# Second attention: relative tiles of both kinds read in runs of 32

## The edit

For the three query groups of the second attention ScalarE now also writes the high half, and a copy of the low half, with height and width exchanged, into two further buffers (`turned`). The high one lies in `stage`, the low one in the memory of the projection weights, which is made larger by taking in the former tap buffers; the load of the second attention's projection weights therefore moves behind the placements of its queries and keys. Kind 0 reads the turned halves, and comes second. VectorE's reuse of the projected queries' buffers waits for the turned copies too. The first attention's relative tiles stay as they were.

```diff
+        wproj16 = wproj_memory[:, :].bitcast(F16)
+        turned = [piece(stage16, 0), piece(wproj16, 0)]
...
+        KINDS = {0: (0, 1), 2: (1, 0)}
+
+        def kind_and_index(l, m):
+
+            return KINDS[l][m // (SIDE // 4)], m % (SIDE // 4)
...
             sp.wait_ge(L[0]["x_done"], CH * NHALF)
-            load_proj(2, 1)
             for n, (t, g) in enumerate(PLAIN_UNITS[2]):
                 if n == CH:
                     place_rel_high(2)
                 place_high(2, t, g, n)
+            load_proj(2, 1)
             sp.wait_ge(L[2]["prep_read"], PREP_TILES[2])
...
                     for a, b in PRODUCTS:
-                        q = q16[l][b].rearrange("p g (h w) -> p g h w", w=SIDE)
-                        q = q[:, :, :, pos] if kind == 0 else q[:, :, pos, :]
+                        source = turned[b] if l == 2 and kind == 0 else q16[l][b]
+                        q = source.rearrange("p g (i s) -> p g i s", s=SIDE)
+                        q = q[:, :, :, pos] if l == 0 and kind == 0 else q[:, :, pos, :]
...
                 for m in range(REL_TILES):
                     n = REL_AT[l] + m
+                    if kind_and_index(l, m) == (0, 0):
+                        pe.wait_ge(turned_ready, 2 * CH)
                     pe.wait_ge(lay["prep_read"], max(n - 5, NHALF * CH))
...
+                def turn(dst, src):
+
+                    nc.scalar.activation(dst.rearrange("p (w h) -> p w h", h=SIDE),
+                                         src.rearrange("p (h w) -> p w h", w=SIDE), ACT.Copy)\
+                        .then_inc(turned_ready, 1)
+
+                def turn_low(g):
+
+                    act.wait_ge(lay["lo"], g + 1)
+                    turn(turned[1][:, g, :], q16[l][1][:, g, :])
+
                 for n, (t, g) in enumerate(PLAIN_UNITS[l]):
                     if l == 2 and n == CH:
+                        turn_low(CH - 1)
                         relative(l)
...
                     nc.scalar.activation(half_of(l, t, g, n, 0), src, ACT.Copy).then_inc(lay["hi"], 1)
+                    if l == 2 and n < CH:
+                        turn(turned[0][:, g, :], src)
+                        if n >= 1:
+                            turn_low(n - 1)
...
+                    if l == 2 and before and before[-1] < CH:
+                        dve.wait_ge(turned_ready, 2 * before[-1] if before[-1] else 1)
```

More of the change, by code:

```diff
@@ L98, in build @@
         arena = sb("arena", [P, CH * 3 * C + KT * P])
-        wproj_memory = sb("wproj", [P, PAD * PAD])
-        taps_memory = sb("taps_memory", [P, 2, PE_TAPS, P])
+        wproj_memory = sb("wproj", [P, PAD * PAD + 2 * PE_TAPS * P])
         qfull = sb("qfull", [P, CH, TOK])
@@ L158, in build @@
         pads = [m.rearrange("p (r c) -> p r c", c=PAD)
-                for m in (wproj_memory[:, :], ka_memory[:, GH * TOK + 2 * CH * TOK:].bitcast(F32))]
+                for m in (wproj_memory[:, 0:PAD * PAD], ka_memory[:, GH * TOK + 2 * CH * TOK:].bitcast(F32))]
         OUT_BANKS = (0, 1, 2, 3, 6, 7)
@@ L176, in build @@
         rstd = probs[:, 1, 2:4, :].rearrange("p h n -> p (h n)")
-        pe_taps = [vbias[:, 0:PE_TAPS * P].rearrange("p (i n) -> p i n", n=P),
-                   taps_memory[:, 0, :, :], taps_memory[:, 1, :, :]]
+        pe_taps = [m.rearrange("p (i n) -> p i n", n=P)
+                   for m in (vbias[:, 0:PE_TAPS * P], wproj_memory[:, PAD * PAD:PAD * PAD + PE_TAPS * P],
+                             wproj_memory[:, PAD * PAD + PE_TAPS * P:])]
         pooled = vgroup[:, :, :].rearrange("p t n -> p (t n)")
@@ L251, in build @@
         prepared = sem("prepared")
-        rel_done = sem("rel_done")
+        turned_ready = sem("turned_ready")
         out_written = sem("out_written")
@@ L422, in place_rel_high @@
             def place_rel_high(l):
-                for kind in range(2):
-                    sp.wait_ge(L[l]["rel_hi"], (kind + 1) * SIDE // 4)
+                for n, kind in enumerate(KINDS[l]):
+                    sp.wait_ge(L[l]["rel_hi"], (n + 1) * SIDE // 4)
                     place_rel(sp, l, kind, 0)
@@ L532, in place_rel_low @@
             def place_rel_low(l):
-                for kind in range(2):
-                    pool.wait_ge(L[l]["prep_read"], REL_AT[l] + (kind + 1) * SIDE // 4)
+                for n, kind in enumerate(KINDS[l]):
+                    pool.wait_ge(L[l]["prep_read"], REL_AT[l] + (n + 1) * SIDE // 4)
                     place_rel(pool, l, kind, 1)
@@ L763, in relative_tile @@
             def relative_tile(l, m, bank):
-                kind, i = m // (SIDE // 4), m % (SIDE // 4)
+                kind, i = kind_and_index(l, m)
                 for p in range(4):
```

## What the kernel has to compute

```python
qkv = (x.reshape(b, hw, c) @ qkv_w.T + qkv_b).reshape(b, hw, 3, nh, hd)
q, k, v = ...                                     # 12 heads, head size 32, 1024 tokens
attn = jnp.einsum('bqd,bkd->bqk', q * scale, k)
r_q = q.reshape(b * nh, h, w, hd)
rel_h = jnp.einsum('bhwc,hkc->bhwk', r_q, rh)
rel_w = jnp.einsum('bhwc,wkc->bhwk', r_q, rw)
attn = attn.reshape(b * nh, h, w, h, w) + rel_h[:, :, :, :, None] + rel_w[:, :, :, None, :]
attn = jax.nn.softmax(attn.reshape(b * nh, hw, hw), axis=-1)
out = jnp.einsum('bqk,bkd->bqd', attn, v)
```

## Baseline

| | |
|---|---|
| time before, median of 3 | 1057.23 us (1054.48 to 1059.75) |
| the profiled execution's own time | 1057.37 us |
| its span | 1055.6 us |
| TensorE matmul busy | 935.9 us (89%) |
| VectorE busy | 682.7 us (65%) |
| ScalarE busy | 441.6 us (42%) |
| GpSimd busy | 486.1 us (46%) |
| chain that ended last, by engine | PE 66%, DVE 21%, ACT 4%, SPq 3%, DMA 3%, issue 3% |
| mean granted clock | 0.932 |

### Its profile

How to read it: one execution, slowest core, us unless ns; L and a number is a source line. 1 busy time by engine, 2 the same in 40 slices (tenths; PEclk the granted TensorE clock), 3 DMA queues, 4 the chain that set the end, 5 groups by cost and what they waited for, 6 DMA issues and landing times.

```text
span 1055.6 us, 11967 instructions
## 1 busy us (share of the span) xinstructions
PE 935.9 (89%) x4786; PEld 356.8 (34%) x4786; DVE 682.7 (65%) x994; ACT 441.6 (42%) x493; POOL 486.1 (46%) x192
## 2 busy tenths in 40 slices
PE   3998685899999987997867899999997899999988
PEld 2345431233333224633533333333234332222223
DVE  4997656766666865226447776666636886767653
ACT  2464342155555540122220255555642215665571
POOL 0010002098888960000230289888940408777781
PEclk9999987599999998788988899999997989999999
DMA  6020442210000004000393000000020510000001
GB/s 209 1 70 21 60 68 65 81 41 12 3 10 11 11 11 153 1 0 0 90 139 71 8 1 12 12 3 10 13 78 22 146 35 1 12 9 5 11 18 64
DMA packets 33171, 41.84 MB, mean 40 GB/s; under 512 B 9600, under 2 KB 24272, under 8 KB 33116
## 3 DMA queue, kind: packets, MB, share of 16 engines
q1 hardware_dynamic: 29788, 33.21, 12.7%
q0 software_dynamic: 3328, 7.87, 4.1%
HBM read 14.79 MB, written 1.57 MB: 15 GB/s over the span
## 4 chain that ended last, share of the span: by engine, by line
PE 66%; DVE 21%; ACT 4%; SPq 3%; DMA 3%; issue 3%; DVEq 0%; ACTq 0%
PE banks L565 65%; DVE negmax_half L1343 6%; DVE probs L1315 5%; SPq L367 3%; DVE xn_o L1448 2%; DMA ka<-stage 2%; DVE xn_o L1468 1%; DMA average<-in_average 1%; ACT probs L1151 1%; DVE xn_o L1245 1%; DVE values L1402 1%; DMA qa<-rinv 1%; DVE stats L1485 1%; DVE probs L1313 1%; DVE values L1240 1%
## 5 line engine op out<-in xcount | busy, mean ns | idle before, releaser
L1343 DVE TENSOR_REDUCE negmax_half<-banks 128x1 f32<-128x512 f32 x576 | 374.3, 687 | 164.9 <-PE banks L565 162.6
L525 POOL TENSOR_TENSOR probs<-probs,arena 128x2048 f32<-128x2048 f32 x52 | 236.8, 4555 | 120.8 <-ACT arena L1151 114.4
L565 PE MATMUL banks<-ka,qa 96*128 96x512 f16 x576 | 232.1, 406 | 36.5 <-DVE negmax_half L1343 19.2
L565 PE MATMUL banks<-qa,ka 97*128 97x512 f16 x576 | 212.8, 387 | 2.8 <-ACT probs L1151 2.7
L1151 ACT ACTIVATE arena<-banks 128x1024 f32<-128x1024 f32 x136 | 137.8, 1024 | 95.9 <-PE banks L565 93.8
L565 PE MATMUL banks<-qb,kb 128*128 128x512 f16 x384 | 147.4, 384 | 0.0
L525 POOL TENSOR_TENSOR probs<-probs,stage 128x2048 f32<-128x2048 f32 x26 | 119.0, 4579 | 18.7 <-ACT stage L1151 15.2
L565 PEld LDWEIGHTS banks<-ka,qa 96*128 96x128 f16 x576 | 56.2, 99 | 190.3 <-DVE negmax_half L1343 139.1
L565 PE MATMUL banks<-xn_o,arena 128*128 128x512 f16 x378 | 96.9, 416 | 14.9 <-DVE xn_o L1245 14.1
L565 PEld LDWEIGHTS banks<-qa,ka 97*128 97x128 f16 x576 | 55.2, 99 | 133.7 <-ACT arena L1151 34.4
L1151 ACT ACTIVATE stage<-banks 128x1024 f32<-128x1024 f32 x64 | 65.2, 1025 | 43.1 <-PE banks L565 40.1
(11 more groups left out here) (178 smaller groups left out, 1014.7 us busy)
## 6 DMA issues: line engine op xcount, KB each, us to landing
qa<-rinv SPq DMA_DIRECT2D x15, 256.0 KB
probs<-in_wqkv SPq DMA_DIRECT2D x6, 576.0 KB, 5.6
ka<-stage SPq DMA_DIRECT2D x48, 64.0 KB, 2.2
qa<-in_wqkv SPq DMA_DIRECT2D x3, 576.0 KB, 8.9
wproj<-in_wproj SPq DMA_DIRECT2D x3, 576.0 KB, 3.9
ka<-in_onehot SPq DMA_DIRECT2D x12, 130.0 KB
x<-in_x SPq DMA_DIRECT2D x3, 512.0 KB, 4.3
kb<-in_onehot SPq DMA_DIRECT2D x12, 128.0 KB
```

Of the source, the lines that this page charges most:

```text
L525: nc.gpsimd.tensor_tensor(prob(l, b, 0), prob(l, b, 0), prob(l, b, t), ALU.add)\
L565: return nc.tensor.matmul(o, lhs, rhs, start=start, stop=stop, skip_group_check=True)
L1343: nc.vector.tensor_reduce(negmax_half[:, n // 2, n % 2:n % 2 + 1], banks[:, bank_of_maximum(l, b, n), :], AX.X, ALU.max, negate=True).then ...
```

## Measured

New time over old: 0.9894, so faster.

| | before | after | ratio, 95% interval |
|---|---|---|---|
| first comparison | 1057.87 us (4 runs) | 1045.76 us (4 runs, 1043.76 to 1049.72) | 0.9894 (0.9851 to 0.9936) |
| second comparison, with the experiments | 1056.22 us (7 runs) | 1047.76 us (4 runs, 1047.06 to 1048.26) | 0.9916 (0.9897 to 0.9935) |
| first profile, span | 1055.6 us | 1042.2 us | |
| second profile, span | | 1045.3 us | |

The kernel is faster: by the ratio of the tighter comparison 8.9 us of 1056.22 (6.9 to 10.9); the two medians lie 8.5 us apart.

The account below looks back on a forecast made before the run. The prediction took the kernel, where the change acts, as bound first by TensorE, then by transfers. Transfers starting 10.2 us earlier, less 0.6 us for overlap, gave 1057.2 - 9.6 = 1047.6 us, range 1045 to 1056 us.

Parts of the forecast that it names:

- the wait keeps its length and moves with its start: Before the first maximum (first matmul of keys and queries): TensorE still stands 14.9 us until placements have landed, only earlier.
- 10.2 us sooner: Transfers of the relative halves: can start when the queue is through with the third query group, 519.6 instead of 529.86.
- 0.6 us off for overlap: Start of the relative halves' transfers: 0.6 us taken off the 10.2 us for overlap with the third query group's last transfers.
- kind 1 in front gains nothing: Strongest opposing case, relative tiles: the strided PSUM write keeps kind 0 at 15.9 us, so putting kind 1 first gains nothing.
- 1058.7 us: Opposing case's total: kind 0 stays slow through its strided PSUM write, and the turned copies add about 1.5 us.
- at the pace of the copies, 4.06 us for eight: Relative tiles of both kinds: once kind 0's strided read is gone, eight tiles take 4.06 us, as kind 1's did.
- The turned copies at 1.06 us each: ScalarE: six added copies at 1.06 us each, priced from a same-sized copy; most fit between high halves, ending near 515.2.
- some 1.1 us later: First relative tile: copied out some 1.1 us later than before, because the last three added ScalarE copies run first.
- The later load of the projection weights: Second attention's projection weights: their load falls behind the placements and costs nothing.

## Review

### Why the prediction was right, and where it was not

**The main cause.** The kernel ends sooner because the transfers of the relative halves started 8.8 us sooner (18.1 us after the first query copy instead of 26.9) and then needed as long as before: 29.2 and 30.7 us from the first placement to the first maximum, against 28.8. The first maximum, the matmul for which TensorE stands waiting, came 8.4 and 6.9 us sooner in the two profiles, and the time fell from 1056.22 to 1047.76 us. What moved that start is the new order, the natural kind (relative height, queries in a row) in front: with the order changed alone the placement was issued at 16.9 us and the kernel took 1048.91 us against 1055.64. That the transfers are the limit there was shown both ways: with the width tiles made twice as fast once more, the keys were issued 3.8 us sooner and the first maximum did not move; with 768 KB of transfers moved behind it, it came 5.1 to 6.7 us sooner and the kernel took 1041.84 us.

**The forecast that the wait keeps its length and moves with its start** held: 28.8 us from the first placement to the first maximum before, 29.2 and 30.7 after. The start was forecast 10.2 us sooner and was 8.8; with 0.6 us off for overlap, which no run tests apart, the first maximum was forecast 9.6 us sooner, and it came 8.4 and 6.9. The time was forecast 1047.6 us, and 1045.76 and 1047.76 were measured.

**The step that failed** is "kind 1 in front gains nothing", said of the case in which the width tiles stay slow. With the order changed alone, and the width tiles as slow as before, the kernel took 1048.91 us against 1055.64 and the first maximum came 5.6 us sooner. The natural kind's placement does not need the width tiles; put first, it was issued at 16.9 us, and its transfers ran under them. With the turned copies alone, the width kind first, the kernel took 1056.07 us, no gain: TensorE stood 8.3 us for the copies, and the first placement was issued at 26.5 us instead of 26.9. So most of the gain is the order's, 6.3 us by its ratio (3.4 to 9.3) of the 8.9 (6.9 to 10.9). What the turned copies add on top is 1.3 to 2.8 us at the first maximum, from one profile with the order alone and two of the kernel after, which are themselves 1.6 us apart; the times do not separate it, as the intervals overlap. What the traces do show is that they close the gap in which the transfers had run dry (a DMA share of 0.37 and 0.50 over 8 us with the order alone, 1.01 and more in the stretches shown of the kernel after). The prediction gave the gain to the faster read and the new order no weight of its own. Its sum still came out, because it counted from the end of the natural kind's copies, which the order alone puts in front. That the sum held with its gain put down to the wrong part is luck. For slow width tiles with the turned copies it gave 1058.7 us, 1.5 of it for the copies; with the width tiles as slow and no turned copies, 1048.91 was measured.

**The width tiles "at the pace of the copies, 4.06 us for eight"** were mis-sized: with the turned copies they took about 8 us, 1.0 us a tile. The prediction had named two differences between the kinds, that the width kind reads every 32nd query and that it writes every fourth PSUM column, and put the whole cost on the read. The write into every fourth PSUM column costs too, a factor of two, which the slower read had hidden: with the write made plain as well, the eight were copied out in 3.97 us. In the kernel before with only the write made plain, a tile took 1.97 us, as before (at a granted clock of 0.50 there; the kernel before made as many matmuls in 2 us at 0.50 as at 1.00). The error cost the sum nothing, because the 4 us stand under the transfers.

**The turned copies at 1.06 us each** were mis-sized too. They took 1.90 to 1.98 us, 11.5 us for the six. A copy of 1024 elements in a row, 1.06 us, was the price taken, but these read with a stride. By the prediction's own times the copies end at 515.2 us of the span, 1.8 us after the first relative matmul, and so ahead of the 2.2 us at which the first tile was copied out before: the "some 1.1 us later" does not follow from them. They ended 4.0 us after it, and the first tile's copy waited for them, 1.8 us later than before. TensorE had six tiles ready by then and ScalarE took eight in 3.13 us, not 4.06, which gave part of it back. What was left is the 1.4 us by which the first placement missed its forecast: the queue was through with the third query group at 16.8 us, as forecast, and the last natural tile was copied out only at 18.1.

**The later load of the projection weights** cost nothing that shows: it was issued at 557.6 us of the span, behind the first maximum (547.1), and the first matmul that reads these weights starts at 767.3 us.

The Trainium skill, page "SBUF — State Buffer", section "Door 1: The DMA port swizzle", says that SBUF has lines of 16 bytes, PSUM lines of 8, that an SBUF access that crosses to a new line pays a penalty, and that any PSUM pattern that isn't contiguous slows matmuls significantly. This case agrees for both, though no run tries another distance and so tests the size of a line: f16 reads 64 bytes apart took 1.97 us a tile, f32 writes 16 bytes apart with plain reads 1.0 us, and with neither the tiles went at the copies' 0.50 us. Beside the strided read, the strided write cost nothing more that shows.

### What to carry to other kernels

When an engine stands waiting for transfers and the DMA engines are full, count from the first transfer that can be issued and by the bytes in front of the wait, not by the engine's work before it. Work that makes data ready for a transfer soonest goes first. Work that these transfers don't need goes behind it and runs beside them: that order alone gave 6.3 us here. Bytes that the waiting instruction doesn't read go behind that instruction: 5.9 us more. Where a matmul is strided on both sides, measure each: here the slower one hid the other, and the second became the limit once the first was mended. And a copy is not priced by its element count alone when its source is strided.

### What the runs showed of the hardware

- TensorE's strided read and strided write do not multiply. A tile of twelve matmuls of 96 columns took 1.97 us with both strided, 1.97 us with the read alone (there at a granted clock of 0.50, at which the kernel with both strided made as many matmuls in 2 us as at 1.00), 0.99 us with the write alone and at most 0.50 us with neither, where the copies out set the pace.
- The cost of the strided read did not follow the clock: with read and write strided 14 matmuls ran in 2 us at 1.00 and at 0.50. That of the strided write did: 0.99 us a tile at 1.00, 1.9 us in the first tiles at 0.50 after TensorE had stood for 8.3 us.
- ScalarE's copy of 1024 elements from SBUF took 1.98 us with reads 128 bytes apart (f32) and 1.90 us with reads 64 bytes apart (f16), against 1.06 us for the f32 source in a row (an f16 source in a row was not measured here). Its copy of 384 elements out of PSUM took 0.49 us whether it read the bank in a row or with a stride of 384 bytes.
